# One ReLU and one sum per drain, and two more split weight tiles, in a feature-interaction kernel

**Profiler page.** The page is one execution under the profiler, slowest core; times in us unless marked ns, Lnnn a source line. Parts: engine busy times, 40 slices in busy tenths (PEclk is TensorE's granted clock), DMA queues, the critical chain, the costliest instruction groups (busy, mean ns, idle before and its releaser), DMA issues.

```text
span 1091.8 us, 11847 instructions
## 1 busy us (share of the span) xinstructions
PE 1051.1 (96%) x3272; PEld 607.9 (56%) x3272; DVE 850.6 (78%) x426; ACT 712.5 (65%) x2477; POOL 731.0 (67%) x389
## 2 busy tenths in 40 slices
PE   2599999999999999999999999999999999999989
PEld 1265555556555555655555565555565555556545
DVE  3588888888888888888888888888888888888740
ACT  0466777766676766677676667777666777766643
POOL 6267676767767666766766676776677676756660
PEclk9799999999999999999999999999999999999989
DMA  7866555566645566655556665555676555566200
GB/s 226 319 239 241 175 186 184 204 246 241 224 170 187 183 223 246 236 210 173 186 188 237 245 236 192 179 187 191 246 246 233 176 185 183 207 231 232 78 1 1
DMA packets 76647, 217.57 MB, mean 199 GB/s; under 512 B 11923, under 2 KB 20372, under 8 KB 76580
## 3 DMA queue, kind: packets, MB, share of 16 engines
q1 hardware_dynamic: 71124, 210.12, 53.6%
q0 software_dynamic: 4096, 4.20, 1.6%
q10 hardware_dynamic: 1360, 2.49, 0.6%
HBM read 174.82 MB, written 8.39 MB: 168 GB/s over the span
## 4 chain that ended last, share of the span: by engine, by line
PE 95%; DMA 2%; POOL 1%; ACTq 0%; ACT 0%; issue 0%; DVE 0%; SPq 0%; DVEq 0%
PE x_ps L560 93%; DMA x_sides<-rows 1%; PE x_ps L567 1%; PE x_ps L651 1%; POOL gathered L209 1%; DMA gathered<-in_table,idx 0%; ACT x_ps L482 0%; ACTq L511 0%; PE xa_ps L640 0%; PE xa_ps L639 0%; DVE feat L339 0%; DMA offs_sb<-in_offs 0%; PE x_ps L659 0%; ACTq L503 0%; DVE feat_x L351 0%
## 5 line engine op out<-in xcount | busy, mean ns | idle before, releaser
L216 POOL TENSOR_TENSOR rest_pool<-feat,part 128x1024 fp32r<-128x1024 f32 x256 | 606.2, 2380 | 295.5 <-ACT part L444 262.6
L381 DVE TENSOR_TENSOR feat<-xa_ps,roll 128x2048 f32<-128x2048 f32 x256 | 582.1, 2284 | 146.5 <-PE x_ps L560 146.5
L560 PE MATMUL x_ps<-feat,w_sb 128*128 128x512 f32 x1392 | 646.8, 598 | 17.0 <-DVE feat L339 12.1
L444 ACT ACTIVATE part<-feat 128x1024 fp32r<-128x1024 f32 x288 | 305.9, 1087 | 260.4 <-DVE feat L381 260.4
L560 PEld LDWEIGHTS x_ps<-feat,w_sb 128*128 128x128 f32 x1392 | 262.0, 190 | 258.6 <-issue 221.4
L560 PE MATMUL x_ps<-part,w_part 128*128 128x512 f32 x576 | 271.5, 552 | 0.0
L560 PE MATMUL x_ps<-part,w_rest 128*128 128x512 f32 x576 | 180.4, 394 | 0.0
L560 PEld LDWEIGHTS x_ps<-part,w_part 128*128 128x128 f32 x576 | 109.4, 190 | 113.4 <-issue 107.5
L482 ACT ACTIVATE x_ps<-x_ps,b_sb 128x64 f32<-128x64 f32 x512 | 150.0, 323 | 34.2 <-PE x_ps L560 34.2
L560 PE MATMUL x_ps<-rest_pool,w_part 128*128 128x512 f32 x512 | 160.3, 394 | 0.0
L209 POOL DMA_INDIRECT gathered<-in_table,idx x128 | 124.2, 970 | 34.6 <-issue 30.2
(11 more groups left out here) (36 smaller groups left out, 145.9 us busy)
## 6 DMA issues: line engine op xcount, KB each, us to landing
roll<-rows SPq DMA_DIRECT2D x256, 512.0 KB, 8.0
xa<-x SPq DMA_DIRECT2D x62, 512.0 KB, 5.4
same<-rows SPq DMA_DIRECT2D x32, 512.0 KB, 4.2
x_sides<-rows SPq DMA_DIRECT2D x120, 128.0 KB, 5.4
rows<-gathered SPq DMA_DIRECT2D x61, 128.0 KB, 1.8
gathered<-in_table,idx POOLq DMA_INDIRECT x128, 3.8
x_sides<-rows ACTq DMA_DIRECT2D x8, 128.0 KB, 6.3
xa<-x ACTq DMA_DIRECT2D x2, 512.0 KB, 7.9
```

Of the source, the lines that this page charges most:

```text
L216: nc.gpsimd.tensor_tensor(rest_pool[:, nth(u, RESTS_POOL, q) % REST_POOL_RING, :], feat2[:, feat_slot(u, q), :], part[:, part_slot(u, q), ...
L381: nc.vector.tensor_tensor(feat2[:, slot:slot + 2, :], xa_ps[:, i].unsqueeze(1).to_broadcast([P, 2, N]), roll[:, u % BS, j:j + 2, :], ALU.m ...
L444: nc.scalar.activation(part[:, slot:slot + len(tiles), :], feat2[:, feat:feat + len(tiles), :], ACT.Copy).then_inc(s_part, len(tiles))
L560: last = nc.tensor.matmul(ps[:, c * BANK:(c + 1) * BANK], w, x[:, c * BANK:(c + 1) * BANK], start=start, stop=stop)
```

**Timings so far.**

- time, median of 3: 1092.1 us
- the profiled execution: its time, its span: 1093.59 us, 1091.8 us
- chain that ended last: PE 95% of the span
- granted TensorE clock, 75 to 1000 us: 1.00
- TensorE idle at its starts: 21.19 us before the first matmul, 12.10 us before that at 42.44 us
- ReLU of one sample out of `x1_ps`, of `x2_ps` (L473, L482), ScalarE: 351 ns, 323 ns, 1,008 of them
- reading the sum of one sample (L473, L482), ScalarE: 246 ns, 244 ns, 1,008 of them
- rounding of one tile (L444), ScalarE: 1087 ns, 288 of them
- indirect gathers (L209), GpSimd: 128 of 970 ns, 34.6 us of idle time ahead of them

**Task.**

```python
def _cin_layer(h, h0, W, b):                    # h0: (512, 32, 64)
    Wr = W.reshape(W.shape[0], Hn, Mn)
    x = jnp.einsum('bhd,bmd,ohm->bod', h, h0, Wr) + b[None, :, None]
    return jax.nn.relu(x)
x1 = _cin_layer(h0, h0, W1, b1)                 # 128 outputs
next_hidden, direct1 = x1[:, :64], x1[:, 64:]
direct2 = _cin_layer(next_hidden, h0, W2, b2)   # 128 outputs
z = jnp.sum(jnp.concatenate([direct1, direct2], axis=1), axis=-1)
h = jnp.concatenate([z, dense_ctx], axis=1)
h = relu(h @ W_top1 + b_top1); h = relu(h @ W_top2 + b_top2)
y = h @ W_top3
```

**Patch.** Each drain becomes one ReLU of ScalarE over all 1,024 columns, and one `tensor_reduce` of VectorE that sums the 64 columns of each sample. The sums of layer 1 stand in VectorE's order ahead of the last product pair of a unit, those of layer 2 after the second pair of the next unit. ScalarE's drain of `x2_ps` comes ahead of its copy of `xa`, and its drain of `x1_ps` after one rounding more. Tiles 3 and 13 are no longer whole but split, so that a unit has five whole and eleven split tiles; GpSimd forms both new rests. TensorE's order within a unit changes with them. Two small buffers of the start are merged into others.

```diff
-PARTS = (0, 2, 4, 6, 8, 10, 12, 15, 14)
+PARTS = (0, 2, 3, 4, 6, 8, 10, 12, 13, 15, 14)
 RESTS_DVE = (15,)
-RESTS_POOL = (0, 2, 4, 6, 8, 10, 12, 14)
+RESTS_POOL = (0, 2, 3, 4, 6, 8, 10, 12, 13, 14)
...
+            def sum1(u):
+                dve.wait_ge(s_x1, u + 1)
+                nc.vector.tensor_reduce(z1[:, u * UB:(u + 1) * UB], x1[:].rearrange("p (b d) -> p b d", d=D),
+                                        AXIS.X, ALU.add).then_inc(s_z1, 1)
+            def sum2(u):
+                dve.wait_ge(s_relu2, u + 1)
+                nc.vector.tensor_reduce(z2[:, u * UB:(u + 1) * UB], x2_ps[:].rearrange("p (b d) -> p b d", d=D),
+                                        AXIS.X, ALU.add).then_inc(s_x2, 1)
...
                 if 1 <= t < U - 1:
                     split_far(t + 1)
+                if t >= 1:
+                    sum2(t - 1)
                 products2(t, 2)
...
                 products2(t, 6)
+                if t + 1 < U:
+                    sum1(t + 1)
                 products2(t, 7)
...
-                for b in samples:
-                    cols = slice(b * D, (b + 1) * D)
-                    last = nc.scalar.activation(x1[:, cols], ps[:, cols], ACT.Relu, bias=b1_sb[:],
-                                                accum_out=z1[:, u * UB + b:u * UB + b + 1])
+                    act.wait_ge(s_z1, u)
+                nc.scalar.activation(x1[:], (x1_ps if u else first_ps)[:], ACT.Relu, bias=b1_sb[:]).then_inc(s_x1, 1)
...
-                for b in samples:
-                    cols = slice(b * D, (b + 1) * D)
-                    last = nc.scalar.activation(x2_ps[:, cols], x2_ps[:, cols], ACT.Relu, bias=b2_sb[:],
-                                                accum_out=z2[:, u * UB + b:u * UB + b + 1])
+                nc.scalar.activation(x2_ps[:], x2_ps[:], ACT.Relu, bias=b2_sb[:]).then_inc(s_relu2, 1)
...
                 whole(u, 1)
                 part_pass(u, 0)
-                whole(u, 3)
+                part_pass(u, 3)
                 part_pass(u, 2)
                 rest_pass(u, 0)
                 whole(u, 5)
+                rest_pass(u, 2)
                 part_pass(u, 4)
-                rest_pass(u, 2)
+                rest_pass(u, 3)
                 whole(u, 7)
...
-                whole(u, 13)
+                part_pass(u, 13)
                 part_pass(u, 12)
                 rest_pass(u, 10)
                 part_pass(u, 15)
                 part_pass(u, 14)
                 rest_pass(u, 12)
+                rest_pass(u, 13)
                 rest_pass(u, 15)
                 rest_pass(u, 14)
```

More of the change, by code:

```diff
@@ L6 @@
 ALU = mybir.AluOpType
+AXIS = mybir.AxisListType
 ACT = mybir.ActivationFunctionType
@@ L34 @@
 PAIRS = (0, 1, 2, 3, 4, 5, 6, 7)
-PARTS = (0, 2, 4, 6, 8, 10, 12, 15, 14)
+PARTS = (0, 2, 3, 4, 6, 8, 10, 12, 13, 15, 14)
 RESTS_DVE = (15,)
-RESTS_POOL = (0, 2, 4, 6, 8, 10, 12, 14)
+RESTS_POOL = (0, 2, 3, 4, 6, 8, 10, 12, 13, 14)
 RESTS_ADD = ()
-MULTS = (("whole", 1), ("part", 0), ("whole", 3), ("part", 2), ("rest", 0), ("whole", 5), ("part", 4), ("rest", 2), ("whole", 7), ("part", 6), ("rest", 4), ("whole", 9), ("part", 8), ("rest", 6), ("whole", 11), ("part", 10), ("rest", 8), ("whole", 13), ("part", 12), ("rest", 10), ("part", 15), ("part", 14), ("rest", 12), ("rest", 15), ("rest", 14))
+MULTS = (("whole", 1), ("part", 0), ("part", 3), ("part", 2), ("rest", 0), ("whole", 5), ("rest", 2), ("part", 4), ("rest", 3), ("whole", 7), ("part", 6), ("rest", 4), ("whole", 9), ("part", 8), ("rest", 6), ("whole", 11), ("part", 10), ("rest", 8), ("part", 13), ("part", 12), ("rest", 10), ("part", 15), ("part", 14), ("rest", 12), ("rest", 13), ("rest", 15), ("rest", 14))
 WHOLE = tuple(q for q in range(T2) if q not in PARTS)
@@ L84, in build @@
         offs_sb = sb("offs_sb", [P, 1], I32)
-        idx = sb("idx", [P, U * NG], I32)
         gathered = sb("gathered", [P, GBS, NG * D])
@@ L102, in build @@
         w1_sb = sb("w1_sb", [P, T1, P])
-        w1x_sum = sb("w1x_sum", [P, P])
         w1x_part = sb("w1x_part", [P, P], F32R)
@@ L112, in build @@
         w1x_sb = feat2[:, 3, 0:2 * P].rearrange("p (t o) -> p t o", o=P)
+        w1x_sum = feat2[:, 4, 0:P]
         b1_sb, b2_sb = sb("b1_sb", [P, 1]), sb("b2_sb", [P, 1])
@@ L150, in build @@
         s_mult1, s_mult2 = sem("s_mult1"), sem("s_mult2")
-        s_x1, s_x2 = sem("s_x1"), sem("s_x2")
+        s_x1, s_z1 = sem("s_x1"), sem("s_z1")
+        s_relu2, s_x2 = sem("s_relu2"), sem("s_x2")
         s_top1, s_t1, s_top2, s_t2 = sem("s_top1"), sem("s_t1"), sem("s_top2"), sem("s_t2")
@@ L210, in gather @@
                     gathered[:, g, n * D:(n + 1) * D], None, table,
-                    bass.IndirectOffsetOnAxis(ap=idx[:, u * NG + n:u * NG + n + 1], axis=0)).then_inc(s_gather[g], 16)
+                    bass.IndirectOffsetOnAxis(ap=ids_sb[:, u * NG + n:u * NG + n + 1], axis=0)).then_inc(s_gather[g], 16)
             def form_rest(u, q):
@@ L219, in _ @@
             pool.wait_ge(s_ids, 32)
-            nc.gpsimd.tensor_tensor(idx[:], ids_sb[:], offs_sb[:].to_broadcast([P, U * NG]), ALU.add).then_inc(s_idx, 1)
+            nc.gpsimd.tensor_tensor(ids_sb[:], ids_sb[:], offs_sb[:].to_broadcast([P, U * NG]), ALU.add).then_inc(s_idx, 1)
             pool.wait_ge(s_idx, 1)
@@ L227, in _ @@
                 form_rest(t, 2)
+                form_rest(t, 3)
                 form_rest(t, 4)
@@ L232, in _ @@
                 form_rest(t, 12)
+                form_rest(t, 13)
                 form_rest(t, 14)
@@ L312, in _ @@
                 else:
+                    sp.wait_ge(s_z1, U)
                     sp.dma_start(z1[0:(CTX - 1) * HSTEP + 1:HSTEP], ctxT).then_inc(s_ctx, 16)
@@ L388, in form_rest @@
                                         part[:, part_slot(u, q), :].bitcast(F32), ALU.subtract).then_inc(s_rest_dve, 1)
+            def sum1(u):
[6 more added lines that the diff above has]
+                                        AXIS.X, ALU.add).then_inc(s_x2, 1)
             dve.wait_ge(s_w1, 64)
             nc.vector.tensor_tensor(w1_sb[:], w1_sb[:], w1b_sb, ALU.add).then_inc(s_w1_ready, 1)
-            nc.vector.tensor_tensor(w1x_sum[:], w1x_sb[:, 0], w1x_sb[:, 1], ALU.add).then_inc(s_w1_ready, 1)
+            nc.vector.tensor_tensor(w1x_sum, w1x_sb[:, 0], w1x_sb[:, 1], ALU.add).then_inc(s_w1_ready, 1)
             dve.wait_ge(s_w1_ready, 2)
-            nc.vector.tensor_copy(w1x_part[:], w1x_sum[:]).then_inc(s_w1_ready, 1)
+            nc.vector.tensor_copy(w1x_part[:], w1x_sum).then_inc(s_w1_ready, 1)
             dve.wait_ge(s_w1_ready, 3)
-            split_rows(w1x_split[:], w1x_sum[:], w1x_part[:], 0).then_inc(s_w1_ready, 1)
+            split_rows(w1x_split[:], w1x_sum, w1x_part[:], 0).then_inc(s_w1_ready, 1)
             dve.wait_ge(s_w2, 32)
@@ L405, in _ @@
             layer1(1)
+            sum1(0)
             for t in range(U):
@@ L420, in _ @@
                 products2(t, 6)
+                if t + 1 < U:
+                    sum1(t + 1)
                 products2(t, 7)
                 form_rest(t, 15)
+            sum2(U - 1)
             for h, cols in enumerate(HEAD_PARTS):
@@ L463, in copy_same, with drain1, drain2 @@
                 nc.scalar.activation(same_ps, same[:, u % SS], ACT.Copy).then_inc(s_same_ps, 1)
-            def drain1(u, samples):
+            def drain1(u):
                 act.wait_ge(s_mult1, (u + 1) * len(MULT1))
                 if u >= 1:
+                    act.wait_ge(s_z1, u)
                     for i in range(A_ARR):
                         act.wait_ge(s_xa[i], u * 16)
-                ps = x1_ps if u else first_ps
-                for b in samples:
-                    cols = slice(b * D, (b + 1) * D)
-                    last = nc.scalar.activation(x1[:, cols], ps[:, cols], ACT.Relu, bias=b1_sb[:],
-                                                accum_out=z1[:, u * UB + b:u * UB + b + 1])
-                if UB - 1 in samples:
-                    last.then_inc(s_x1, 1)
-            def drain2(u, samples):
-                act.wait_ge(s_mult2, (u + 1) * len(MULTS))
-                for b in samples:
-                    cols = slice(b * D, (b + 1) * D)
-                    last = nc.scalar.activation(x2_ps[:, cols], x2_ps[:, cols], ACT.Relu, bias=b2_sb[:],
-                                                accum_out=z2[:, u * UB + b:u * UB + b + 1])
-                if UB - 1 in samples:
-                    last.then_inc(s_x2, 1)
+                nc.scalar.activation(x1[:], (x1_ps if u else first_ps)[:], ACT.Relu, bias=b1_sb[:]).then_inc(s_x1, 1)
+            def drain2(u):
+                act.wait_ge(s_mult2, (u + 1) * len(MULTS))
+                nc.scalar.activation(x2_ps[:], x2_ps[:], ACT.Relu, bias=b2_sb[:]).then_inc(s_relu2, 1)
             def relu_top1(h):
@@ L521, in _ @@
             copy_same(1)
-            drain1(0, range(UB))
+            drain1(0)
             act.wait_ge(s_x1, 1)
@@ L531, in _ @@
                     round_far(t + 1)
```

(12 more changed lines are left out.)

**Predicted.** The prediction took TensorE to bound the kernel: 1092.1 us, less 19.8 for two more split tiles in 32 units and 2.3 for the drain ahead of the last unit, gives 1070 us, range 1064 to 1079.

**After the run.** Change in run time: +13.7%.

The changed kernel took 1242.01 us, the median of 4 runs (1239.84 to 1242.91), against 1091.98 us before. The ratio is 1.137, with a 95% interval of 1.1357 to 1.1384: 150 us slower, where 22 us faster had been forecast.

A forecast was written before the change was run, and what follows sets the result against it.

The forecast's parts named there:

- TensorE bounds the kernel: Whole kernel: TensorE, busy 1051.1 us, never waits in the middle; its saved work shortens the unit if other engines keep pace.
- the saving of 0.31 us for each tile moved from whole to split: TensorE's layer 1: a whole tile takes 1.71 us, a split one 1.40; two tiles in 32 units save 19.8 us.
- The drain ahead of the last unit: Last unit: TensorE's 4.92 us wait for a drain falls to about 2.6 us, saving 2.3 us.
- VectorE goes to 28.9 us a unit and GpSimd to 27.6: Each unit: two sums raise VectorE from 26.6 us, two rests GpSimd from 22.8; both stay below TensorE's about 31.5.
- ScalarE is freed: Each unit: ScalarE loses some 17 us of drains, gains 4.4; GpSimd's 262.6 us of rounding waits mostly shrink, freeing room.
- The rival that the prediction took most seriously: VectorE's unit reaches 32.3 us or more through slower sums, rests or waiting product slots; kernel near 1100 us; slower: 0.04.
- A chance of 0.04 for slower: Whole kernel: the chance given to a slower outcome, beside 0.93 for faster and 0.03 for the same.

**Why the prediction was wrong.**

**The main cause.** Every unit has a small VectorE step, `split_x`, that the change does not touch: 512 columns, both inputs in SBUF, 0.75 us when GpSimd is still (the first one of the kernel before). The change makes GpSimd form three rests without a gap at just the moment when `split_x` is due, 6.96 us, and in the changed kernel `split_x` never got through before the third had ended: it takes 7.79 us instead of 2.27. TensorE's layer 1 needs it and stands still some 4.05 us in each of 27 units and 5.9 in one more, 115.2 us in all. Making GpSimd wait for `split_x` before its second rest, with nothing else altered, took `split_x` to 3.2 us and the kernel from 1242.0 to 1069.35 us, and TensorE's waits of 115.2 us for it came to one of 1.1 us. This is the cause, shown by taking it away.

**The rest of the difference fits the clock.** 1242.0 - 1069.35 is 172.7 us, and 115.2 of it is the wait itself. From 605.3 us on TensorE stood idle for 4 us; it was granted a mean of 0.78 of full speed in the wait and of 0.58 in the 6 us behind it, means between its two levels of 1.2 and 2.4 GHz. The next eight matmul instructions took from 610.06 to 615.33 us, 5.27 us, where with the added wait they took from 616.21 to 619.34, 3.13 us. That is 2.1 us in this unit. It was 38.0 us long, most others 37.2 or 37.9. The 57.5 us that remain are 2.05 us for each of the 28 stops, so they fit; no run holds the clock up by itself.

**That TensorE bounds the kernel, so that a microsecond of its work is one of the unit: right on a condition that failed.** With GpSimd's added wait, which lets `split_x` through, a unit took 31.43 us, from 615.77 to 647.20, against the 31.5 that had been forecast, and the kernel 1069.35 us against 1070. So the saving of 0.31 us for each tile moved from whole to split was right, 0.62 us in a unit of 32.05. The drain ahead of the last unit too: TensorE's wait of 4.92 us for it fell to 2.44, where 2.6 was forecast.

**That VectorE goes to 28.9 us a unit and GpSimd to 27.6, both below TensorE's 31.5: this is the step that failed.** It added up durations of the trace of before as if an instruction kept its length wherever it stood. The sums (1.21 us) and the rests (2.44 us) came out near what had been put in. But `split_x` had already shown 2.27 us in the middle of the kernel against 0.75 at its start, on the same 512 columns, and that factor of three was the sign that its length is set by what GpSimd does beside it. VectorE came to 1098.0 / 32 = 34.3 us a unit, and 220.9 us of the 1098.0 are `split_x`. With GpSimd's added wait VectorE was busy 30.1 us a unit (964.0 / 32) and GpSimd 28.4 (909.1 / 32), still above the forecast, and that was little enough.

**That ScalarE is freed, so that GpSimd's waits for a rounding mostly shrink and leave room: right in direction, wrong in size, and its price was missed.** Some 17 us of drains were to leave ScalarE in a unit. But the ReLUs and the readings of a drain overlap: the one of `x2_ps` took 4.64 us (526.40 to 531.04), the one of `x1_ps` 4.82 (534.37 to 539.19), some 9.5 us together. ScalarE's busy time fell from 22.3 to 16.9 us a unit (712.5 / 32, 540.9 / 32), by 5.4 us and not by 12.6. GpSimd's waits fell from 262.6 to 175.0 us, by a third. This size did not decide the outcome. The price did: the gap of 3.84 us in which GpSimd had waited for a rounding behind the drain of `x2_ps` was also the window in which `split_x` got through. Each half of the change leaves such a window. With the new drains alone, and nine split tiles, GpSimd ends the rest of tile 0 early enough to wait 0.82 us for a rounding, and the kernel took 1088.7 us; with eleven split tiles and the slow drains of before, there is a gap of 2.16 us, and it took 1092.5 us. Together GpSimd starts that rest later, at 601.77, 1.60 us behind the start of ScalarE's drain (before, 0.34 us ahead of it), and the next rounding is done before the rest ends: no gap.

**The rival that the prediction took most seriously was sums or rests that slow each other, or product slots that wait for the new rests.** The direction, VectorE and GpSimd side by side, was right, and the instructions were the wrong ones: the sums took 1.21 us and the product pairs kept 2.28. Its price, near 1100 us, left out that one step could be held up by a whole run of the other engine's, and that TensorE's clock would fall as well. A chance of 0.04 for slower was too low for a change that alters when two engines meet.

The Trainium skill's page "SBUF — State Buffer", under "Who interferes with whom", says that a VectorE instruction with two inputs in SBUF contends with a GpSimd instruction that reads SBUF, and that one with at most one such input does not, outside VectorE's modes that use both pairs of ports. The runs agree: `split_x` is held up, whichever of the two instructions tried makes it, and so is `rest_dve`, VectorE's rest of tile 15 (1.24 us with the new drains alone, 1.88 in the changed kernel), while the product pairs, which have one input in PSUM, and the sums are not. Under "SBUF: two separate sides" the same page says that whichever of the two starts first has the ports for its whole instruction, and the other blocks. `rest_dve` agrees with it in most units of the kernel with eleven split tiles and the drains of before: it starts 0.35 us after a rest and ends behind it, and the next rest then takes 3.41 us instead of 2.38. `split_x` differs, and the measurement decides: its recorded start is 0.27 us ahead of the first rest, and yet it ends behind the third.

**What to carry to other kernels.**

Before adding up busy times of VectorE and GpSimd, look for a VectorE instruction with two SBUF inputs whose duration differs from place to place: here the difference was a wait for GpSimd, and it could last for the whole of GpSimd's unbroken run. An engine's idle gap can be the window in which another gets its turn. When a change closes it, put a wait there that holds the run back until the short, critical instruction is through. Here a wait of 0.64 us of GpSimd in a unit was worth 172.7 us. The new drains alone had given 0.3% and the split tiles alone nothing; both with that wait made a kernel that is 2.1% faster (1.9 to 2.4%).

**What the runs showed of the hardware that was not expected.**

- `split_x`, a VectorE instruction with two inputs in SBUF, did not get its turn between three GpSimd rests that followed one another without a gap, in any of 28 units: 7.79 us for 0.75 us of work, ended 0.56 us behind the third. Where GpSimd paused after one rest, `split_x` ended 0.55 to 0.57 us behind that rest, in four kernels; the shortest pause that GpSimd made of itself was 0.82 us, with the drains alone.
- `rest_dve`, which has two such inputs too, did get its turn between rests without a gap: with the split tiles alone it took 3.1 us in 22 units, ended 1.08 us behind the rest that was under way, and the next rest took 3.4 us instead of 2.4. In one unit it took 9.18 us, behind four rests. What decides is open.
- The two operations tried for `split_x`, `scalar_tensor_tensor` and, in one run, `tensor_tensor`, both took 7.79 us.
- A stop of 4.06 us was enough for TensorE's granted clock to fall to a mean of 0.58 in the 6 us that follow. With the split tiles alone, where the waits were mostly 0.60 us a unit, it was 1.00 from 520 to 1000 us.
